# Two-layer graph network on one core: the first transposed load of layer 2 is issued before the last byte store, the last linears are re-ordered, and both code paths share one block

**Profiler page.** One profiled execution on the slowest core, in us unless ns is written; L12 is line 12 of the kernel. 1 busy time (PEld: TensorE's weight loads), 2 busy tenths in 40 slices (PEclk: granted clock), 3 DMA queues, 4 the chain that ended last, 5 costly groups with the idle time before them and its releaser, 6 DMA issues.

```text
span 1004.6 us, 17047 instructions
## 1 busy us (share of the span) xinstructions
PE 960.5 (96%) x5248; PEld 513.2 (51%) x5248; DVE 745.0 (74%) x1878; ACT 612.1 (61%) x762; POOL 181.2 (18%) x495
## 2 busy tenths in 40 slices
PE   5789999999999999999999999999989999999984
PEld 3445555555555555555555555555444454444573
DVE  4568898898988989889898898988963544455464
ACT  4557788787888888888888878888741000000010
POOL 1002231421213313233132331322120000000000
PEclk9998999999999999999999999999989999999998
DMA  9927999989988889889998899988791244422400
GB/s 247 213 95 178 227 249 210 267 218 203 243 218 246 226 203 241 221 236 231 206 240 231 220 240 207 247 230 210 168 203 36 65 100 100 99 70 61 95 27 23
DMA packets 372033, 182.11 MB, mean 181 GB/s; under 512 B 352544, under 2 KB 361760, under 8 KB 361760
## 3 DMA queue, kind: packets, MB, share of 16 engines
q1 hardware_dynamic: 372000, 181.70, 74.1%
HBM read 72.35 MB, written 20.97 MB: 93 GB/s over the span
## 4 chain that ended last, share of the span: by engine, by line
PE 91%; DVE 4%; DMA 2%; issue 1%; ACT 1%; SPq 0%; DVEq 0%
PE s_E L435 33%; PE s_O L448 21%; PE s_E L493 19%; PE s_O L450 11%; PE s_E L485 2%; PE s_E L389 2%; PE s_E L534 2%; DMA s_M<-s_PT 2%; DMA s_A<-in_adj_dram 0%; DVE s_M L929 0%; DVE s_negs L947 0%; PE s_E L407 0%; PE s_O L407 0%; DMA s_x<-in_x_dram 0%; DVE s_sup L884 0%
## 5 line engine op out<-in xcount | busy, mean ns | idle before, releaser
L448 PE MATMUL s_O<-s_sup,s_PT 128*128 128x512 f16 x1024 | 337.4, 381 | 4.9 <-DVE s_x L1026 4.9
L435 PE MATMUL s_E<-s_hT,s_hI 128*128 128x512 f16 x1536 | 336.7, 379 | 0.9 <-DVE s_logits L888 0.9
L450 PE MATMUL s_O<-s_sup,s_PT 128*128 128x256 f16 x1024 | 280.4, 274 | 0.0
L435 PEld LDWEIGHTS s_E<-s_hT,s_hI 128*128 128x128 f16 x1536 | 150.1, 98 | 179.2 <-issue 1.3
L493 PE MATMUL s_E<-s_M,s_hT 128*128 128x512 fp8e4 x896 | 197.5, 379 | 0.1
L675 ACT ACTIVATE s_M<-s_M,s_negmax 128x1024 f32<-128x1024 f32 x128 | 145.5, 1137 | 57.0 <-DVE s_negmax L924 57.0
L448 PEld LDWEIGHTS s_O<-s_sup,s_PT 128*128 128x128 f16 x1024 | 100.6, 98 | 127.3 <-issue 7.8
L863 DVE SCALAR_TENSOR_TENSOR s_junk<-s_A 128x1024 f16<-128x1024 f32 x128 | 157.4, 1230 | 3.9 <-DMA s_A<-in_adj_dram 3.9
L917 DVE CUSTOM_DVE_ANT_0 s_M<-s_E,s_negs 128x1024 f32<-128x1024 f32 x128 | 156.4, 1222 | 0.3 <-issue 0.3
L685 ACT ACTIVATE s_M<-s_M 128x1024 f16<-128x1024 f32 x96 | 101.5, 1057 | 67.4 <-DVE s_M L929 56.1
L493 PEld LDWEIGHTS s_E<-s_M,s_hT 128*128 128x128 f16 x896 | 87.6, 98 | 100.8 <-issue 0.4
(11 more groups left out here) (123 smaller groups left out, 715.4 us busy)
## 6 DMA issues: line engine op xcount, KB each, us to landing
s_A<-in_adj_dram SPq DMA_DIRECT2D x64, 1024.0 KB, 5.1
adj<-s_U SPq DMA_DIRECT2D x16, 1024.0 KB, 5.1
s_x<-in_x_dram SPq DMA_DIRECT2D x8, 512.0 KB, 4.3
out_dram<-s_A SPq DMA_DIRECT2D x32, 128.0 KB, 1.7
s_PT<-s_M SPq DMA_TRANSPOSE x96, 4.5
s_PT<-s_X SPq DMA_TRANSPOSE x32, 4.4
s_PT<-in_L_gnn_edge_w_dram SPq DMA_DIRECT2D x1, 256.0 KB, 3.8
s_PT<-in_L_gnn_weight_dram SPq DMA_DIRECT2D x1, 256.0 KB, 4.0
```

The source lines that it names most:

```text
L435: last = nc.tensor.matmul(E[w % NE][:, half * CH:(half + 1) * CH], hI[:, b, s, k, :], hT[:, m, k, col:col + CH], start=(n == 0), stop=(n = ...
L448: nc.tensor.matmul(O[b][:, :], PT[:, w, t * P:(t + 1) * P], sup[:, j, :], start=(j == 0), stop=False)
L450: last = nc.tensor.matmul(O[b][:, 0:D], PT[:, w, PC + t * P:PC + (t + 1) * P], sup[:, j, 0:D], start=False, stop=(j == NB - 1))
```

**Starting point.**

| what | value |
|---|---|
| time, median of 3 (lowest to highest) | 1007.56 us (1007.49 to 1008.85) |
| the profiled execution's own time | 1006.54 us |
| its span in the trace | 1004.6 us |
| TensorE busy / VectorE busy / ScalarE busy | 960.5 / 745.0 / 612.1 us |
| SyncE waits from 700 to 760 us: for `diag_added` (L273), for the last byte store (L346) | 6.2 us, 3.5 us |
| median from issue to landing, 690 to 800 us: transposes of `M` into `PT`; transposes of `adj8`; byte store | 4.8; 7.0; 3.9 us |
| VectorE writes the low halves of the last block, piece 0 to 3 (L929), starting at | 720.61, 722.97, 725.32, and up to 727.71 us |
| VectorE ends the last column split (L947) | 730.01 us |
| matmuls of the degrees (L461) | 739.16 to 739.94 us |
| first aggregation matmul of layer 2 (L493) | 745.22 us |
| granted clock, 725 to 730, 730 to 735, 735 to 740, 740 to 745 us | 1.00, 0.50, 0.82, 1.00 |
| VectorE ends the tail of row block 29 (L998) | 988.40 us |
| VectorE ends the last output rows (L1241); flag copy (L1245) starts | 997.32; 997.24 us |

**Task.**

```python
# x (4096, 256) f32; adj (4096, 4096) f32 of zeros and ones, symmetric, ones on its diagonal
def gnn0(x, adj, weight, bias, node_w, edge_w):
    node_att = softmax(x @ node_w, axis=0)
    h = x @ edge_w
    e = where(adj > 0, h @ h.T, -9e15)
    edge_att = softmax(e, axis=1)
    return adj * (node_att * edge_att) @ (x @ weight) + bias

def gnn1(H, adj, W, b):
    A = adj + eye(n)
    d = sum(A, axis=0) ** -0.5
    return tanh((d[:, None] * A * d[None, :]) @ H @ W.T + b)

x = layernorm(x + gnn0(x, adj, ...))
x = layernorm(x + gnn1(x, adj, ...))
```

**Change tried.** On SyncE, `load_transposed(0, ...)` comes before the store of the last byte pair, and the wait for that last store moves behind `load_transposed(1, ...)`. On TensorE, the linears in the last pair start after step 13 and not after step 7, and the last two linears become one sequence of twelve matmuls whose first eight read only the high halves. The flag is copied and read on every engine inside layer 2, both paths' programs stand in one block, and the general path begins with a meeting of the five engines.

```diff
@@ sync, in split_path @@
             step(NB - 2, 0, lambda h: adj_halves[NB - 1, h])
-            store_pair(NB - 1, pair_rows(NB // 2 - 1))
...
             for w in range(W):
                 sp.wait_ge(pt_loaded[w], 16 * (NB - 1))
-            sp.wait_ge(u_stored, 16 * (NB // 2))
+            sp.wait_ge(u_stored, 16 * (NB // 2 - 1))
             load_transposed(0, pair_rows(0))
+            store_pair(NB - 1, pair_rows(NB // 2 - 1))
             for w in range(W):
                 transpose_piece(NB - 1, 1, w)
             load_transposed(1, pair_rows(1))
+            sp.wait_ge(u_stored, 16 * (NB // 2))
...
+            sp.wait_ge(flag_ready, 1)
+            bad["sp"] = sp.value_load(flag[0:1, 0:1], min_val=0, max_val=1)
             for j in range(NB - 4 * 2, NB):
                 store_row(j, j % 2, out_rows[j])
@@ tensor, in split_path @@
-            def aggregate_pair(c, linears):
+            def aggregate_pair(c, start, linears):
...
-                    if jj == 7:
+                    if jj == start:
                         pe.wait_ge(hb_split, 2 * (NQ - 1) + 2 * c)
-                    if jj >= 7 and (jj - 7) % 6 == 0 and linears:
+                    if jj >= start and (jj - start) % 6 == 0 and linears:
                         linear(*linears.pop(0))
...
-            aggregate_pair(0, [(NB - 8 + c, c) for c in range(4)])
-            aggregate_pair(1, [(NB - 4 + c, 4 + c) for c in range(2)])
-            pe.wait_ge(hb_split, 2 * (NQ + 1))
-            for c in range(2, 4):
-                linear(NB - 4 + c, 4 + c)
+            aggregate_pair(0, 7, [(NB - 8 + c, c) for c in range(4)])
+            aggregate_pair(1, 13, [(NB - 4 + c, 4 + c) for c in range(2)])
+            last_terms = [(k, s, m) for s, m in ((0, 0), (0, 1), (1, 2)) for k in range(KD)]
+            pe.wait_ge(lin_biased, NB - 2)
+            for n, (k, s, m) in enumerate(last_terms):
+                if m == 0:
+                    pe.wait_ge(hb_high, 2 * NQ + k + 1)
+                elif s == 1:
+                    pe.wait_ge(hb_split, 2 * NQ + k + 1)
+                for c in range(2, 4):
+                    last = nc.tensor.matmul(LIN[c % 2], hm16_rows[:, 1, s, k, c // 2, c % 2, :], w16[:, m, :, k, :],
+                                            start=(n == 0), stop=(n == len(last_terms) - 1))
+                    if n == len(last_terms) - 1:
+                        last.then_inc(lin_ready, 1)
+            pe.wait_ge(flag_ready, 1)
+            bad["pe"] = pe.value_load(flag[0:1, 0:1], min_val=0, max_val=1)
@@ vector, in split_path (scalar and gpsimd read the flag at their ends) @@
+            dve.wait_ge(bad_all, 1)
+            nc.vector.tensor_copy(flag[:, :], guard[:, 5:6]).then_inc(flag_ready, 1)
+            dve.wait_ge(flag_ready, 1)
+            bad["dve"] = dve.value_load(flag[0:1, 0:1], min_val=0, max_val=1)
             links[0] = before2 + per_group * (NQ - 3)
             second_layer(NQ - 2, 0)
...
-            dve.wait_ge(bad_all, 1)
-            nc.vector.tensor_copy(flag[:, :], guard[:, 5:6]).then_inc(flag_ready, 1)
-            dve.wait_ge(flag_ready, 1)
@@ each engine, in general_path @@
-            with pe.If(pe.value_load(flag[0:1, 0:1], min_val=0, max_val=1) != 0):
+            with pe.If(bad["pe"] != 0):
+                pe.sem_inc(left_split, 1)
+                pe.wait_ge(left_split, 5)
@@ split_path and general_path @@
-        block = ctx.enter_context(nc.Block())
@@ build: one nc.Block() around both paths @@
```

More of the change, by code:

```diff
@@ L41, in rows, with split_path @@
     return t[:, bass.ds(i, 1), :].rearrange("p a d -> p (a d)")
-def split_path(nc, flag, adj8, x, adj, w0, b0, node_w, edge_w, w1, b1, out):
+def split_path(nc, block, bad, flag, adj8, x, adj, w0, b0, node_w, edge_w, w1, b1, out):
     N, D = x.shape
@@ L616, in _ @@
             nc.gpsimd.partition_all_reduce(guard[:, 5:6], guard[:, 4:5], P, RMAX).then_inc(bad_all, 1)
+            pool.wait_ge(flag_ready, 1)
+            bad["pool"] = pool.value_load(flag[0:1, 0:1], min_val=0, max_val=1)
         @block.scalar
@@ L818, in _ @@
                     tanh(NB - 4 + 2 * c + j, j)
+            act.wait_ge(flag_ready, 1)
+            bad["act"] = act.value_load(flag[0:1, 0:1], min_val=0, max_val=1)
         @block.vector
@@ L1242, in _, with general_path @@
                                         ALU.subtract, ALU.mult).then_inc(y_ready, 1)
-            dve.wait_ge(bad_all, 1)
-            nc.vector.tensor_copy(flag[:, :], guard[:, 5:6]).then_inc(flag_ready, 1)
-            dve.wait_ge(flag_ready, 1)
-def general_path(nc, flag, x, adj, w0, b0, node_w, edge_w, w1, b1, out):
+def general_path(nc, block, bad, left_split, x, adj, w0, b0, node_w, edge_w, w1, b1, out):
     N, D = x.shape
@@ L1371, in general_path @@
         out_rows = out.rearrange("(b p) d -> b p d", p=P)
-        block = ctx.enter_context(nc.Block())
         @block.sync
         def _(sp):
-            with sp.If(sp.value_load(flag[0:1, 0:1], min_val=0, max_val=1) != 0):
+            with sp.If(bad["sp"] != 0):
+                sp.sem_inc(left_split, 1)
+                sp.wait_ge(left_split, 5)
                 sp.dma_start(edge_sb[:, :, :], edge_w.rearrange("(k p) d -> p k d", p=P)).then_inc(w_loaded, 16)
@@ L1588, in _ @@
         def _(pool):
-            with pool.If(pool.value_load(flag[0:1, 0:1], min_val=0, max_val=1) != 0):
+            with pool.If(bad["pool"] != 0):
+                pool.sem_inc(left_split, 1)
+                pool.wait_ge(left_split, 5)
                 nc.gpsimd.memset(ident[:, :], 0.0).then_inc(ident_zero, 1)
@@ L1637, in _ @@
         def _(act):
-            with act.If(act.value_load(flag[0:1, 0:1], min_val=0, max_val=1) != 0):
+            with act.If(bad["act"] != 0):
+                act.sem_inc(left_split, 1)
+                act.wait_ge(left_split, 5)
                 act.wait_ge(bias_ready, 1)
@@ L1723, in _ @@
         def _(dve):
-            with dve.If(dve.value_load(flag[0:1, 0:1], min_val=0, max_val=1) != 0):
+            with dve.If(bad["dve"] != 0):
+                dve.sem_inc(left_split, 1)
+                dve.wait_ge(left_split, 5)
                 links = [0]
@@ L1908, in build @@
     adj8 = nc.dram_tensor("adj8", (adj.shape[0] // 2, adj.shape[1]), U16).ap()
-    with nc.sbuf_tensor("flag", [P, 1], I32) as flag:
-        split_path(nc, flag, adj8, x, adj, w0, b0, node_w, edge_w, w1, b1, out)
-        general_path(nc, flag, x, adj, w0, b0, node_w, edge_w, w1, b1, out)
+    with (nc.sbuf_tensor("flag", [P, 1], I32) as flag, nc.semaphore("left_split") as left_split,
+          nc.Block() as block):
+        bad = {}
+        split_path(nc, block, bad, flag, adj8, x, adj, w0, b0, node_w, edge_w, w1, b1, out)
+        general_path(nc, block, bad, left_split, x, adj, w0, b0, node_w, edge_w, w1, b1, out)
 _INS = ['x', 'adj', 'L0_gnn_weight', 'L0_gnn_bias', 'L0_gnn_node_w', 'L0_gnn_edge_w', 'L1_gnn_W', 'L1_gnn_b']
```

**Estimate beforehand.** The prediction took TensorE to bound the kernel, busy for 960.5 of 1004.6 us. Gains of about 6.5, 1.8 and 2 us summed to 10.3 us, giving 997.2 us, between 994.5 and 1001.5.

**After the run.** Run time went down by 0.92%.

The changed kernel takes 999.5 us in the median of four runs (996.61 to 1000.43), against 1008.2 us before (1007.49 to 1010.33, with the runs made beside it). The ratio is 0.9908, with a 95% interval from 0.9885 to 0.9931. That is about 8.7 us, or 0.9%, faster. The profiled execution took 1000.43 us.

The account below looks back on a forecast made before the run.

Parts of the forecast that it names:

- the start of layer 2: First term, at the last product of layer 1: an earlier first transposed piece lets layer 2 start earlier; gain about 6.5 us.
- What held the last product: Before layer 1's last product: 4.9 us idle awaits the first transposed piece, not VectorE; the piece lands 3 to 4.4 us earlier.
- the degrees, VectorE's scaling and layer 2's start should follow earlier: After layer 1's last product: these steps move earlier with it, within the first term's gain of about 6.5 us.
- the lower clock in the last product: At layer 1's last product: idle time cost clock, nine tiles at 0.64 us against 0.32 later, 2.9 us in all.
- The last pair: Second term, the last pair's linears: the 2.53 us wait goes, VectorE's tails then set L1209's start; gain about 1.8 us.
- The end of the program: Third term, last output to span end, 7.3 us: one block boundary and five flag reads leave it; estimated 2 us.

**Why the prediction was partly right and partly wrong.**

The main cause first. The kernel became 8.7 us faster (1008.2 to 999.5 us) because three stretches in which TensorE idled, or in which everything else was over, became shorter: the start of layer 2 came 3.5 us earlier in its stretch, the last outputs 1.8 us earlier, and the end of the program lost 4.3 us. Of the first, 1.7 us were given back to a lower clock behind it. With each part alone in the kernel before, the new DMA order gave 3.3 us (95% interval 0.9 to 5.2), the one block with the early flag 3.1 us (1.8 to 5.0), and the new order of the last linears 1.65 us (0.1 to 3.1). The intervals overlap, so no part is shown to dominate.

**The predicted total** was 10.3 us, for 997.2 us within 994.5 to 1001.5. The time lay 2.3 us above it. The direction and the range held, but in part by luck: one term was much too large (6.5 us for the start of layer 2, of which 1.8 us came) and another too small (2 us for the end, where 4.3 us came), and they partly made up for each other.

**What held the last product.** The prediction read the 4.9 us wait against the profile's own label: not VectorE, but the first transposed piece, queued on SyncE behind the store and the adjacency load. That was right. In a kernel with the same DMA order the profile names the DMA for the same 4.9 us. With the new order the piece went out 20.77 us behind the one before, at the loop's own pace, the wait shrank to 0.5 us, and the product ran at a granted clock of 1.00, where its start had run at 0.50. Counted from the first piece of row block 30, the product ended 7.2 us earlier (36.7 us, not 43.9), so up to there the 6.5 us were, if anything, too few.

**What that was worth.** Here the prediction failed, in the step "the degrees, VectorE's scaling and layer 2's start should follow earlier", sized at 6.5 us. The degrees and the scaling did follow: VectorE wrote the scale at 736.89, where it had been 742.45. The start of layer 2 did not, as it has another input, the second adjacency load, which goes out only behind the last piece of the product and lands some 9 us later. In the kernel before it was issued at 736.01 and landed after 9.0 us, at 745.0; the aggregation started at 745.22. This landing came with the end of the slow product, to 0.2 us, and so no wait was shown. With this load where it was, a product that ended earlier could not have started layer 2 more than 0.2 us earlier. With the one block and the early flag, but the old DMA order, the clock happened to come back sooner; the product ended at 743.6, not 745.2, and TensorE waited 2.45 us for this load. After the change it was issued at 733.33 and landed at 743.11, and TensorE waited 3.8 us. From the first piece of row block 30 to the aggregation the time fell by 3.5 us, not by 6.5. This is the load's own gain: counted from that piece it was issued 4.3 us earlier, as the pieces ahead of it were, and took 0.8 us longer to land.

**The clock.** The prediction counted 2.9 us for the lower clock in the last product, nine tiles at 0.64 us instead of 0.32, and that loss went. Its size was that of one execution: after the same 4.9 us of idle time another kernel with the old DMA order ran only about four tiles at 0.64 us, which is 1.4 us. But the new wait brought one back: the clock was 0.71 from 745 to 750 us, the first 23 aggregation matmuls took 0.296 us each instead of 0.216, and the stretch up to the last groups became 1.7 us longer. The net gain at the border of the layers was thus 1.8 us in this profile (3.52 - 1.69). With the new DMA order alone the clock stayed at 1.00 after a wait of 2.8 us, and 4.3 us of the stretch were gained.

**Where the rest sits.** Moving the second load ahead of the store removed its wait, but put 5.6 us of idle time before the product, with a lower clock behind it, and the time was 1000.6 us. With the store moved behind it, it still landed 8.6 us after its issue, against 8.9 and 9.8 us in two kernels with the store ahead of the pieces; the time was 996.4 us, whose interval overlaps that of the change. So the limit of this border is the row of DMAs behind VectorE's last pieces: VectorE writes four pieces one after another, SyncE takes about 9.6 us (723.66 to 733.28) from the first to the last, and the load needs 8.6 us or more after them. What makes up those 8.6 us was not taken apart.

**The last pair.** The prediction said that TensorE's wait of 2.5 us would go but that VectorE's chain of small instructions would bound the stretch, with 1.8 us to gain. It was 1.82 us, in the changed kernel and with this part alone. What made it right was to look at what VectorE was doing while TensorE waited.

**The end of the program.** The direction was right, the size was not: 2 us were an estimate, and 4.3 us were measured (7.3 us down to 2.9 us from the last output to the end of the span). With one block and the flag still read at the end, 5.2 us were left; so the boundary between two blocks cost about 2.1 us and the late flag about 2.5 us, and the prediction's 2 us covered one of the two. The flag read cost something where it went: VectorE stood 0.96 us in layer 2, of which about 0.24 us reached TensorE.

**What to carry to other kernels.**

When an input that comes late is made to come earlier, look up the landing times of every other input of what follows, also of those for which no wait is shown: one that lands within a few tenths of a microsecond of the start is a second bound that hides behind the first. If the program's wait count says that the engine named by the profile was long done, the one that released it is another, and a second profile of the same order can name it, as it did here. What stands behind the last output is paid in full: here a block boundary cost about 2.1 us and the late flag about 2.5 us, with no engine shown as busy.

**What the runs showed of the hardware.**

- A transposing load of 1 MB from DRAM holds SyncE's queue for 4.6 to 5.4 us when it goes out first, and landed 6.7 to 7.6 us after its issue with no pieces ahead of it, but 8.6 to 9.9 us after it behind four pieces. From 729 to 732 us, with transposes alone in flight, the DMA engines moved 212 GB/s.
- How far the clock falls after a wait, and for how long, can't be told from the wait's length alone. After 4.9 to 5.0 us of idle time before the last product, in four kernels with the old DMA order, about 9, 4, 9 and 8 tiles took 0.64 us before the rest took 0.32. Ahead of the aggregation, waits of 2.59 and 2.81 us left it at 1.00, while one of 2.45 us and one of 3.76 us were followed by 0.55 (747 to 750 us) and 0.71 (745 to 750 us). The Trainium skill's page "TensorE: Matmul & The Clock Gate" (Part 1) says that the point at which the clock rises under sustained matmuls varies from run to run. The counts of slow tiles agree with that, though they come from one trace each of four kernels.
- The same showed at the start of the kernel, where nothing was changed. TensorE waited 4.8 us in both profiles, ran 24 matmuls in 5.34 us before and 4.16 us after, waited again (0.9 and 2.1 us), and started on the second row block's scores at 82.31 us in both. The same 48 matmuls then took 10.52 us in the profile before and 12.18 us in the one after, with a granted clock of 1.00 and 0.57 from 82 to 86 us:

```profile
82.31 10.52 PE L435 MATMUL s_E<-s_hT,s_hI 128*128 128x512 f16 x48 [0.88 <-DVE s_logits L888]
```

```profile
82.31 12.18 PE L436 MATMUL s_E<-s_hT,s_hI 128*128 128x512 f16 x48 [2.06 <-DVE s_logits L904]
```

  That is the 1.65 us by which the profile after was late before it came to the change. The kernel with the new DMA order alone had it too (12.21 us), the one with only the shared block and the early flag had not (10.52 us), nor had the changed kernel with the second load ahead of the store (10.52 us, after a wait of 1.8 us). Such differences may be part of why runs of one kernel lie up to 7 us apart (1005.31 to 1011.99 us for the kernel before); that was not shown.
